# Second batch's context on ScalarE's queue, context transposes ahead of the layer norm, score shifts ahead of values

### Which function is being tuned?

```python
# x (16, 56, 128), cond (16, 128), ctx (16, 1500, 128), all float32
nx = layer_norm(x, gamma, beta)
scores = einsum('bth,bph->btp', nx @ Wq, ctx @ Wk) * H ** -0.5
evidence = einsum('btp,bph->bth', softmax(scores), ctx @ Wv)
combined = concatenate([nx, evidence, broadcast(cond)], -1)
router_probs = softmax(combined @ router_W + router_b)
h = silu(einsum('btc,ecr->bter', combined, e_w1) + e_b1)
routed = sum((einsum('bter,erh->bteh', h, e_w2) + e_b2) * router_probs[..., None], -2)
g = sigmoid(silu(combined @ gate_w1 + gate_b1) @ gate_w2 + gate_b2)
x1 = x + g * (routed @ out_w + out_b)

xq, xkv = ada_ln(x1, cond, Wss_q), ada_ln(ctx, cond, Wss_kv)   # plain layer norm, scale and shift from cond
q, k, v = heads(xq @ Wq + bq), *heads(xkv @ Wkv + bkv)         # 16 heads of 8
attn = softmax(einsum('bqhd,bkhd->bhqk', q, k) / sqrt(8))
out = x1 + einsum('bhqk,bkhd->bqhd', attn, v) @ Wp + bp
```

### Which lines change?

Three things are changed. ScalarE's queue issues R and the three chunks of the second batch's context, as its first instructions; SyncE issues the rest in its old order. On TensorE, five idle products become two, and the transposes of chunk 0 of both batches take their place, ahead of the layer norm's spread; the transposes of chunk 1 of the first batch come ahead of the first product with nxT. In the units of the second block, the spread of the maxima stands ahead of the value products of its unit instead of behind them, and in group 2 the sum stands at unit 8 behind the group's end instead of 7, the projection at 10 instead of 12.

```diff
--- before.py
+++ after.py
@@ -65,7 +65,7 @@
 FREE_BANKS = UNITS - 8
 VALUES_AFTER = (9, 13, 16)
 VALUES_LAST = (9, 11, 12, 13)
-SUM_AFTER, Y_AFTER, COPY_AT = 7, 12, 5
+SUM_AFTER, Y_AFTER, COPY_AT = (7, 7, 8, 7), (12, 12, 10, 12), 5
 VALUES_COPY = range(6, 6 + TPC)
 TAIL = 14
 HV = NF * H + E
@@ -96,7 +96,7 @@
 BESIDE = sorted([(7, 1, "yc", 0)]
                 + [(SETS[k][3] - LEAD, 4, "m", k) for k in range(1, len(SETS))]
                 + [(KT * g + KT + after, stage, name, g) for g in range(GROUPS)
-                   for after, stage, name in ((SUM_AFTER, 2, "sum"), (Y_AFTER, 5, "y"))])
+                   for after, stage, name in ((SUM_AFTER[g], 2, "sum"), (Y_AFTER[g], 5, "y"))])
 
 
 TURNS = (["Wqk", "bT"] + [f"cT{b}_{c}" for c in range(NC) for b in range(B)] + ["rT0", "ss", "kvc", "wc0"]
@@ -273,6 +273,7 @@
                 sp.dma_start(dst, src).then_inc(sem(f"loaded_{name}"), 16)
 
             def load_context(b, c):
+
                 tiles = slice(TPC * c, TPC * c + TPC)
                 for lo, hi in KP_PARTS:
                     load(f"ctx{b}_{c}", ctxn[b][lo:hi, tiles, :], a["ctx"][b].rearrange("(p t) d -> p t d", t=KT)[lo:hi, tiles, :])
@@ -283,10 +284,8 @@
 
             load("A", pa[:, :], a["A"])
             load("B", pb[:, :], a["B"])
-            load("R", rows[:, :], a["R"])
             for c in range(NC):
-                for b in range(B):
-                    load_context(b, c)
+                load_context(0, c)
             load_sources(0)
             load("C", pc[:, :], a["C"])
             load("F", pf[:, :], a["F"])
@@ -496,7 +495,9 @@
 
             pe.wait_ge(sem("bias_parts_ready"), 1)
             fill("bT", tr(turn_bank("bT")[0:3 * NF, 0:128], bias_parts[:, :, :].rearrange("p k f -> p (k f)"), ident))
-            idle(5)
+            idle(2)
+            transposes(0, 0)
+            transposes(1, 0)
             blocks = rows[:, R_AT["blocks"]].bitcast(BF16)
 
             def biases():
@@ -522,13 +523,11 @@
                 pe.wait_ge(sem(f"rstd{b}_steps"), NEWTON)
                 fill(u, tr(turn_bank(u)[0:KT, 0:KP], rstd[b][:, :], ident[0:KP, 0:KP]))
 
-            transposes(0, 0)
             layer_norm_spread(0)
-            transposes(1, 0)
+            transposes(0, 1)
             pe.wait_ge(sem("nx_ready"), 1)
             pe.wait_ge(*been_read("Wqk"))
             mm(bank[2][:, 0:Q], Wqk[:, :], nxT[:, :], start=True, stop=True).then_inc(sem("q0_ready"), 1)
-            transposes(0, 1)
             transposes(1, 1)
             biases()
             pe.wait_ge(sem("q0T_ready"), 1)
@@ -754,16 +753,20 @@
                 if 2 < k < FIRST - 1:
                     idle(1)
             stages = {"yc": lambda _: shift_projection(),
-                      "m": spread_maxima, "sum": sums, "y": project}
+                      "sum": sums, "y": project}
             for n in range(UNITS + TAIL):
                 for k in maxima_at(n):
                     maxima(k)
                 if n < UNITS:
                     scores(n)
+                for name, k in beside(n):
+                    if name == "m":
+                        spread_maxima(k)
                 for k in values_at(n):
                     values(k)
                 for name, k in beside(n):
-                    stages[name](k)
+                    if name in stages:
+                        stages[name](k)
 
 
         @block.scalar
@@ -779,6 +782,11 @@
                 u = f"cT{b}_{c}"
                 copy(u, ctxT[b][:, c * CH:(c + 1) * CH], turn_bank(u)[:, 0:CH])
 
+            nc.scalar.dma_start(rows[:, :], a["R"]).then_inc(sem("loaded_R"), 16)
+            for c in range(NC):
+                tiles = slice(TPC * c, TPC * c + TPC)
+                for lo, hi in KP_PARTS:
+                    nc.scalar.dma_start(ctxn[1][lo:hi, tiles, :], a["ctx"][1].rearrange("(p t) d -> p t d", t=KT)[lo:hi, tiles, :]).then_inc(sem(f"loaded_ctx1_{c}"), 16)
             act.wait_ge(sem("loaded_A"), 16)
             run(condTh[:, :], condT, ACT.Tanh, scale=0.5).then_inc(sem("condTh_ready"), 1)
             act.wait_ge(sem("xc_ready"), 1)
```

### Where does the old version spend its time?

The page is one execution under the profiler, slowest core; times in us unless marked ns, Lnnn a source line. Parts: engine busy times, 40 slices in busy tenths (PEclk is TensorE's granted clock), DMA queues, the critical chain, the costliest instruction groups (busy, mean ns, idle before and its releaser), DMA issues.

```text
span 96.6 us, 2649 instructions; the slowest of 8 cores (94.5 to 96.6 us)
## 1 busy us (share of the span) xinstructions
PE 87.9 (91%) x1001; PEld 62.3 (65%) x1001; DVE 67.5 (70%) x204; ACT 58.0 (60%) x143; POOL 16.7 (17%) x49
## 2 busy tenths in 40 slices
PE   5978989999999998999998999999999999889940
PEld 1646436898978875977844457567766776668740
DVE  1456794879471898998979999977998799403030
ACT  5226442644005656769999899867675777577310
POOL 7400000000075200000595711040101010100000
PEclk9999999985999999999999999999999999999998
DMA  1989981089871275679929289800000000000000
GB/s 46 171 233 281 289 297 51 6 208 198 226 267 28 43 286 147 148 186 222 204 70 217 80 210 215 231 10 0 7 0 0 7 0 0 18 1 3 7 0 12
DMA packets 4697, 11.17 MB, mean 116 GB/s; under 512 B 1065, under 2 KB 1321, under 8 KB 4684
## 3 DMA queue, kind: packets, MB, share of 16 engines
q1 hardware_dynamic: 4684, 10.99, 44.1%
HBM read 6.31 MB, written 0.07 MB: 66 GB/s over the span
## 4 chain that ended last, share of the span: by engine, by line
PE 70%; DMA 8%; SPq 6%; DVE 5%; ACT 5%; issue 4%; POOL 0%; DVEq 0%; ACTq 0%
PE bank L712 11%; PE bank L655 9%; PE bank L690 9%; DMA pd<-D 8%; SPq L273 6%; PE bank L472 6%; PE bank L480 5%; PE bank L457 3%; DVE mx L1181 3%; PE bank L723 2%; PE bank L450 2%; PE bank L733 2%; PE bank L511 2%; PE bank L437 2%; PE bank L583 2%
## 5 line engine op out<-in xcount | busy, mean ns | idle before, releaser
L1181 DVE TENSOR_REDUCE mx<-bank 112x1 f32<-112x500 f32 x48 | 29.7, 671 | 3.5 <-PE bank L655 3.4
L690 PE MATMUL bank<-qblk,kst 98*128 98x112 bf16 x192 | 16.8, 213 | 1.2 <-ACT P0T L922 0.4
L655 PE MATMUL bank<-kst,qblk 98*128 98x500 bf16 x48 | 17.5, 378 | 0.3 <-DVE mx L1181 0.2
L690 PEld LDWEIGHTS bank<-qblk,kst 98*128 98x128 bf16 x192 | 12.4, 98 | 8.2 <-ACT qblk L776 2.3
L922 ACT ACTIVATE ctxT<-bank 125x448 f32<-125x448 f32 x18 | 9.0, 545 | 2.8 <-PE bank L690 2.6
L437 PE MATMUL bank<-warm 128*128 128x512 bf16 x22 | 7.9, 451 | 1.2 <-DVE warm L996 1.2
L712 PE MATMUL bank<-ctxT,vs 125*32 125x112 f32 x144 | 8.6, 262 | 0.0
L825 ACT ACTIVATE vs<-bank,rstd 125x128 f32<-125x128 f32 x24 | 7.0, 377 | 1.3 <-PE bank L480 1.3
L655 PEld LDWEIGHTS bank<-kst,qblk 98*128 98x128 bf16 x48 | 4.8, 102 | 4.3 <-issue 2.3
L922 ACT ACTIVATE pd<-bank 125x448 f32<-125x448 f32 x12 | 6.2, 545 | 2.0 <-PE bank L690 1.9
L712 PEld LDWEIGHTS bank<-ctxT,vs 125*32 125x32 f32 x144 | 6.5, 109 | 0.4
(11 more groups left out here) (207 smaller groups left out, 177.1 us busy)
## 6 DMA issues: line engine op xcount, KB each, us to landing
kst<-kpc SPq DMA_DIRECT2D x24, 187.5 KB, 3.3
rB<-r_scr SPq DMA_DIRECT2D x2, 750.0 KB, 6.0
ctxn<-ctx SPq DMA_DIRECT2D x6, 224.0 KB
pd<-D SPq DMA_DIRECT2D x1, 513.5 KB, 4.3
pe<-E SPq DMA_DIRECT2D x1, 512.0 KB, 8.2
pd<-D SPq DMA_DIRECT2D x1, 449.5 KB, 7.5
pf<-F SPq DMA_DIRECT2D x1, 449.5 KB, 8.8
pc<-C SPq DMA_DIRECT2D x1, 448.0 KB, 8.2
```

Source lines behind the costliest of these rows:

```text
L655: mm(bank[maxima_bank(n)][:, 0:CH], qblk[:, b, w, :], kst[b][:, w, c * CH:(c + 1) * CH], start=True, stop=True).then_inc(sem("a_full"), 1)
L690: last = mm(score_bank(n)[:, j * W2:(j + 1) * W2], kst[b][:, w, t * KP:t * KP + KW], qblk[:, b, w, 0:W2], start=True, stop=True)
L1181: v.tensor_reduce(mx[:, n // NC, n % NC:n % NC + 1], bank[maxima_bank(n)][0:W2, 0:CH], AX.X, ALU.max).then_inc(sem("a_free"), 1)
```

### What were the times without the change?

| | |
|---|---|
| time, median of 3 runs | 98.31 us (98.18 to 107.31) |
| profiled execution, its own time | 98.45 us |
| its span on the slowest core (core 0) | 96.6 us; other cores 94.5 to 96.2 us |
| granted TensorE clock, mean | core 0 0.980, core 1 0.981, the others 0.990 to 0.998 |
| PE busy | 87.9 us (91%) |
| DVE busy | 67.5 us (70%) |
| ACT busy | 58.0 us (60%) |
| POOL busy | 16.7 us (17%) |
| chain that ended last | PE 70%, DMA 8%, SyncE's issues 6%, DVE 5%, ACT 5% |
| DMA | 11.17 MB, mean 116 GB/s |

### What happened to the run time?

The kernel now needs 1.4% more time.

The kernel became slower: the ratio to the kernel before is 1.014, 95% interval [1.008, 1.020] (median of all five executions 104.56 us, lowest 99.63; before 98.74 and 98.18). Measured once more it was 1.008 [1.002, 1.013]. Every ratio here is taken to executions of the kernel before that ran beside those of the run; it leaves out the executions that are over 1.5% longer than the fastest of the same kernel or have one half of the cores behind the other at a lower clock, so that 1.014 rests on two executions of the changed kernel and 1.008 on eight.

The account below looks back on a forecast made before the run. The prediction took the head to be bound by arrival of data, with TensorE nearly full behind it; head 0.6, steady part 0.2 and tail 0.4 sum to 1.2 us, so 98.3 - 1.2 = 97.1 us, range 95.8 to 98.7.

Parts of the forecast that it names:

- The forecast's term for the head: In the head, TensorE gives back its 0.51 us wait and some other gaps, two transposes filling what idle products held: 0.6 us.
- TensorE's wait of 0.51 us for D: In the head, TensorE waits 0.51 us before its products with D start at 14.51 us; the change can win this back.
- the forecast's 0.5 to 1 us: In the head, D is issued about 2.8 us sooner but lands only perhaps 0.5 to 1 us sooner, DMA engines being full.
- The way to the other side: ScalarE's issues delay the layer norm, the first context load lands later, clocks drop; head grows 2 us: 100.4 us.
- The late square: In the head, seven loads beside the table load make ScalarE's first square about 0.7 us later; the scores have as much slack.
- shifts ahead of values: In the steady part, where TensorE stands only 0.36 us from 71 to 84 us, this order gives 0.2 us.
- group 2's sum and projection: In the tail, the sum skips the 0.27 us accumulator copy and the 0.58 us projection leaves the last stretch: 0.4 us.
- The spared clock loss: A fuller TensorE at the start might spare the slowest core part of a stretch at clock 0.79: up to 1.7 us.

### Why was the prediction wrong?

The forecast was 97.1 us, 1.2 us less than before; the kernel took 1.4% more, and 0.8% more when measured again.

**The cause.** The measured loss comes from the move of the loads to ScalarE's queue. With nothing but these loads put back on SyncE, the changed kernel took 0.989 of the time before [0.982, 0.996] instead of 1.014. With nothing but the loads moved, the kernel before took 1.006 [1.002, 1.010].

**Which cores lose.** The middle core, as the median over all cores and executions, took 95.8 us with the change and 95.6 before, in the repeated measurement: what the loads cost it, the second half's order gave back. With the loads put back it took 94.85, against 95.7 for the kernel before beside it. The slowest core sets the time, and in the executions behind the ratio 1.008 it took 97.4 us in the mean against 96.6.

**How it works.** The second queue changed which bytes came first. In the first 7 us it brought more of them, 165 GB/s against 144 on core 0; from 7 to 14.5 us it brought none more, 282 GB/s against 290. A and B, issued by SyncE at the same times as before, landed 3.2 and 4.0 us after their issue instead of 2.6 and 2.8, while the second batch's chunks and R ran beside them. The first chunk was issued 0.4 us sooner, yet the first transpose started at 8.04 us instead of 7.20 (medians of eight cores), on core 0 behind a wait of 1.26 us. The Trainium skill ("DMA: Bandwidth & Descriptors", Issuing engines are not separate DMA queues) says that transfers issued by different engines run on the same 16 DMA engines and interleave, and that issuing from several saves only the sequencer's time. The trace agrees: D went out at 4.51 us instead of 7.01, and from 7 to 14.5 us the rate did not rise. The delay of A, B and the first chunk is measured here; which of the three costs the time was not measured apart.

**The step that failed.** The forecast's term for the head was a gain of 0.6 us, made of TensorE's wait of 0.51 us for D and some of its other gaps; for A, B and the first chunk, which TensorE needs before D, it put nothing. Both halves failed. The wait was read on core 0, and only two of the eight cores showed one (0.51 and 0.40 us); core 0 was also the emptiest from 7 to 14.5 us (TensorE busy 6.45 us, median of the eight 6.88). D did land sooner, 0.75 us in the median and 1.4 on core 0, as the forecast's 0.5 to 1 us had it. But the chain through A, B and the first chunk (layer norm, nxT, the first scores at 11.41 us instead of 10.80 on core 0) became later, and from the first scores on TensorE has work for 3.04 us up to D's product (14.45 - 11.41). On core 0 the two cancelled, 14.45 us against 14.51; on the other seven cores D's product came later, by 0.10 us at least. In place of the gain of 0.6 us the runs show a loss of 0.5 us at D's product (14.69 against 14.22, medians) and of 1.0 us at the first maximum reduction (46.66 against 45.69), half of it by lost clock.

**The way to the other side.** The prediction gave a slower kernel by over 2% a chance of 0.06 and named how it would come: two loads running side by side land the first one later, TensorE idles, and its clock drops on more cores. That mechanism is what happened, at 1.4% instead of the 2 us named. The late square, named beside it, came 0.67 us later (5.38 us against 4.71), as forecast, and there was slack for most of it: with only ScalarE's square delayed, to 5.16 us, the ratio was 0.998 [0.994, 1.003].

**The clock.** It fell on more cores of the profile after the change: four below 1.00 in some stretch ahead of 29 us instead of one. A drop near 21 us cost 1.5 us (9.02 us for a stretch of the head that took 7.49 on a core with a whole clock). The core that had stood 2.23 us for the first chunk then ran eight transposes in 1.90 us instead of 1.04, and ended at 103.3 us. In the executions behind the ratios, a core with a mean granted clock of 0.970 or less occurred in 7 of 10 of the changed kernel and in none of 48 of the kernel before. Counted over every execution, it occurred in 15 of 19 of the changed kernel and 8 of 65 of the kernel before, in 2 of 10 with only the loads moved, in 6 of 12 with the loads moved and TensorE's old head, in 1 of 5 with only the loads put back, and in none of 10 with nine idle products in place of two. So it goes with the moved loads, and nine idle products remove it; whether it also takes TensorE's new head, with two idle products instead of five, is open. Open too is whether the whole change is worse than its parts (1.006 x 0.993 = 0.999 against 1.014 and 1.008): with the old head and the moved loads the ratio was 1.004 [0.998, 1.010], which overlaps with both. And the clock is not all: with nine idle products the early loss was gone but for one core of the profile, and the middle core still took 95.55 us, against 94.85 with the loads put back.

**The second half.** Here the prediction was right in size, with one step wrong. It gave 0.2 us for shifts ahead of values and 0.4 us for group 2's sum and projection, 0.6 us together; measured were 47.45 - 46.96 = 0.5 us on nearly every core, and 0.993 [0.989, 0.997] with this part alone. Its two halves were not measured apart. The step that group 2's sum no longer waits for the accumulator's copy of 0.27 us did not come: TensorE waited 0.15 us for it before and 0.20 after, on core 0. That the projection leaves the last stretch did come.

**The spared clock loss.** The prediction hoped that a fuller TensorE at the start would spare the slowest core up to 1.7 us. TensorE became emptier from 7 to 14.5 us, 6.00 us instead of 6.45 on core 0 and 6.19 instead of 6.88 in the median. On core 0 the transposes that took the place of idle products waited 1.26 us for their data.

### What carries over to other kernels?

From 7 to 14.5 us, where the DMA engines were already busy 0.97 of the time, a second queue added no bytes, and in the first 7 us, where it did, they were not those needed first: list which transfer is needed first and ask what each new neighbour takes from it, before asking what the late transfer wins. A wait that one core shows may be missing on the others: read it on all of them before counting on it. Work that waits for a transfer is no filler for a gap; an idle product is, but only if it ends before the data come, and nine of them took 3.37 us on one core where they were counted at 0.22 us each. And on several cores the slowest one sets the time, so a change that makes one core in eight lose its clock costs more than the medians of the cores show (here 0.8% of the time in the repeated measurement, with the middle core 0.2 us longer).

### What was not expected of the hardware?

Issues on ScalarE's queue are not of fixed cost. Six context loads took 2.51 us as the first instructions and 5.46 us when issued at 5.13 us behind the other loads, 0.42 and 0.91 us each, and ScalarE did nothing else meanwhile (ratio 1.107). ScalarE's table load of 1.28 us moved from 0.72 to 3.89 us when loads were issued ahead of the first activation. The granted clock stood at 1.00 in the view of stretches (7 to 11 us on core 7 of the kernel with nine idle products) also where products ran slower than at the full level: nine idle products of 512 columns took 3.37 us there, 0.37 each, and in the kernel before five of them took 1.24 us, 0.25 each.
